# Opening of an attention and expert kernel reordered: x and projection weights first, expert weights prepared inside the loop a step later

## What was changed

The loads of the query and key weights and of the gates move from SyncE's queue to ACT's, so that x and the context are first in SyncE's. The row statistics of the first group run on DVE ahead of the subtractions of the weights. Only the query, key and value weights are prepared before the pipeline; what the output projection, the gate, the router and `b2` need is prepared at the end of step -3 (`late_weights` on ACT, DVE and PE). In steps -3 and -2 the statistics of the next group are taken at chunk 7 instead of at the end of the step. The ACT work on a slice of the expert weights moves from the end of the step to chunks 9 and 10 of the next step, POOL's from before the second normalization of that step to after the scatter, and SyncE's load to the end of its step.

```diff
@@ SyncE
-            sp.dma_start(wraw[:, 0:2, :], wq.rearrange("(t p) n -> p t n", p=P)).then_inc(s_["w_in"], 16)
-            sp.dma_start(wraw[:, 2:4, :], wk.rearrange("(t p) n -> p t n", p=P)).then_inc(s_["w_in"], 16)
...
             load_x(Group(0))
-            sp.dma_start(gate[:, :], g2.partition_broadcast(P)).then_inc(s_["g_in"], 16)
-            sp.dma_start(bqk[:, 0, :], bq).then_inc(s_["bias_in"], 16)
-            sp.dma_start(bqk[:, 1, :], bk).then_inc(s_["bias_in"], 16)
+            sp.dma_start(bqk[:, 0, :], bq).then_inc(s_["bqk_in"], 16)
+            sp.dma_start(bqk[:, 1, :], bk).then_inc(s_["bqk_in"], 16)
+            sp.dma_start(wraw2[:, 0:2, :], wv.rearrange("(t p) n -> p t n", p=P)).then_inc(s_["w_in2"], 16)
...
-            sp.dma_start(wraw2[:, 0:2, :], wv.rearrange("(t p) n -> p t n", p=P)).then_inc(s_["w_in2"], 16)
-            sp.dma_start(wraw2[:, 2:4, :], wo.rearrange("(t p) n -> p t n", p=P)).then_inc(s_["w_in2"], 16)
+            sp.dma_start(wraw2[:, 2:4, :], wo.rearrange("(t p) n -> p t n", p=P)).then_inc(s_["w_in3"], 16)
...
@@ SyncE, step: behind the key images, ahead of send_max
-
-                    wait(sp, s_["ew_r8"], a.count(2))
-                    wait(sp, s_["ew_lo"], a.count(2))
-                    sp.dma_start(w1r[:, :], w1[:, ...]).then_inc(ew_in, 16)
-                    sp.dma_start(w2r[:, :], w2[:, ...]).then_inc(ew_in, 16)
...
@@ SyncE, step: last in the step
+                if a.real():
+
+                    wait(sp, s_["ew_r8"], a.count(2))
+                    wait(sp, s_["ew_lo"], a.count(2))
+                    sp.dma_start(w1r[:, :], w1[:, ...]).then_inc(ew_in, 16)
+                    sp.dma_start(w2r[:, :], w2[:, ...]).then_inc(ew_in, 16)
@@ POOL, step: behind ys, ahead of the second normalization; now behind the scatter, ahead of norm_scale and xn of the next group
-                if p.real():
-
-                    wait(pool, s_["ew_hi"], p.count(2, 2))
-                    g_.tensor_tensor(w1s[:, 1, ...], ..., ALU.subtract).then_inc(s_["ew_lo"], 1)
-                    g_.tensor_tensor(w2s[:, 1, ...], ..., ALU.subtract).then_inc(s_["ew_lo"], 1)
...
+                if p.real():
+
+                    wait(pool, s_["ew_hi"], p.count(2, 2))
+                    g_.tensor_tensor(w1s[:, 1, ...], ..., ALU.subtract).then_inc(s_["ew_lo"], 1)
+                    g_.tensor_tensor(w2s[:, 1, ...], ..., ALU.subtract).then_inc(s_["ew_lo"], 1)
                 if nxt.real():
@@ ACT
-            act.wait_ge(s_["g_in"], 16)
-            a_.activation(tg[:], gate[:], ACT.Tanh).then_inc(s_["tanh_done"], 1)
+            act.dma_start(wraw[:, 0:2, :], wq.rearrange("(t p) n -> p t n", p=P)).then_inc(s_["w_in"], 16)
+            act.dma_start(wraw[:, 2:4, :], wk.rearrange("(t p) n -> p t n", p=P)).then_inc(s_["w_in"], 16)
+            act.dma_start(gate[:, :], g2.partition_broadcast(P)).then_inc(s_["g_in"], 16)
             act.wait_ge(s_["w_in"], 32)
...
-            act.wait_ge(s_["bias_in"], 16 * 8)
+            act.wait_ge(s_["bqk_in"], 32)
             a_.activation(bqk8[:], bqk[:], ACT.Copy, scale=WS).then_inc(s_["w_hi"], 1)
...
+            def late_weights():
+                act.wait_ge(s_["g_in"], 16)
+                a_.activation(tg[:], gate[:], ACT.Tanh).then_inc(s_["tanh_done"], 1)
+                act.wait_ge(s_["bias_in"], 16 * 6)
+                a_.copy(bvb[:], bvc[:].unsqueeze(2).to_broadcast([P, KT, P])).then_inc(s_["bv_wide"], 1)
+                a_.activation(b2raw[:], b2raw[:], ACT.Copy, scale=WS).then_inc(s_["w_hi"], 1)
+                a_.activation(rw_raw[:], rw_raw[:], ACT.Copy, scale=WS).then_inc(s_["w_hi"], 1)
+                act.wait_ge(s_["w_hi"], 6)
+                a_.copy(b2hl[:, 0, :], b2raw[:]).then_inc(s_["b2_hi"], 1)
+                a_.copy(rw_s[:, 0, :, :], rw_raw[:]).then_inc(s_["b2_hi"], 1)
...
+                act.wait_ge(s_["bvwo_ready"], 1)
...
+                a_.copy(wo_s[:, 0, :, :], wraw2[:, 2:4, :]).then_inc(s_["w_hi"], 1)
...
@@ ACT, step
-                a, n1, g, f = s.plus(3), s.plus(1), s, s.plus(-1)
+                a, p, n1, g, f = s.plus(3), s.plus(2), s.plus(1), s, s.plus(-1)
                 for c in range(CHUNKS):
                     if g.real():
                         exp_chunk(g, c)
...
+                    if p.real() and c == 9:
+                        expert_raw(p)
+                    if p.real() and c == 10:
+                        expert_hi(p)
                     if f.real() and c in X2_AT:
                         x2_whole(a, f, 1 - X2_AT[c], X2_AT[c])
...
-                if a.real():
-
-                    expert_raw(a)
-                    expert_hi(a)
+                if s.off == -3:
+                    late_weights()
@@ DVE
             def carry(site):
 
-                v_.tensor_copy(carry_v[:, site:site + 1], tg[:, 0:1])
+                v_.memset(carry_v[:, site:site + 1], 0.0)
...
@@ DVE, step
+                    if nxt.real() and a.real() and not n1.real() and c == 7:
+                        next_stats(nxt)
...
-                if nxt.real():
-
-                    dve.wait_ge(x_in[nxt.par], nxt.halved(16, 16))
-                    wait(dve, s_["xn_done"], nxt.count(1))
-                    for b in range(GB):
-                        x_stats(b)
-                    stats_2(st1, mv1, "ln1_st", "ln1_mv", nxt, 0)
+                if nxt.real() and n1.real():
+                    next_stats(nxt)
+                if s.off == -4:
+                    next_stats(nxt)
+                    early_weights()
+                if s.off == -3:
+                    late_weights()
@@ PE
-            pe.wait_ge(s_["av_set"], 1)
-            pe.wait_ge(s_["bv_wide"], 1)
-            pe.wait_ge(s_["w_in2"], 32)
-            for t in range(KT):
-                last = t_.matmul(AV[0][:, 0:D], bvb[:, t, :], wraw2[:, 2 + t, :], start=(t == 0), stop=(t == KT - 1))
-            last.then_inc(s_["bvwo_ready"], 1)
             pe.wait_ge(s_["pool_set"], 1)
-            pe.wait_ge(s_["w_lo"], 5)
+            pe.wait_ge(s_["w_lo"], 3)
...
```

More of the change, by code:

```diff
@@ L239, in build @@
         M = [pb("M0"), pb("M1")]
-        names = """consts w_in w_in2 w_raw8 w_hi w_lo g_in tanh_done bias_in bv_wide bvwo_ready
+        names = """consts w_in w_in2 w_in3 bqk_in w_raw8 w_hi w_lo g_in tanh_done bias_in bv_wide bvwo_ready
         gb_a gb_done row_in pool_set av_set b2_hi b2_lo b2_rows
@@ L376, in step @@
                                      ).then_inc(k_out, 16)
-                    wait(sp, s_["ew_r8"], a.count(2))
-                    wait(sp, s_["ew_lo"], a.count(2))
-                    sp.dma_start(w1r[:, :], w1[:, a.count(SLICE * KT * H):a.count(SLICE * KT * H, SLICE * KT * H)]).then_inc(ew_in, 16)
-                    sp.dma_start(w2r[:, :], w2[:, a.count(SLICE * D):a.count(SLICE * D, SLICE * D)]).then_inc(ew_in, 16)
                 send_max(n1)
@@ L403, in step @@
                                  x[n1.count(GB):n1.count(GB, GB), :, :].rearrange("b p n -> p b n")).then_inc(xr_in[n1.par], 16)
+                if a.real():
+                    wait(sp, s_["ew_r8"], a.count(2))
+                    wait(sp, s_["ew_lo"], a.count(2))
+                    sp.dma_start(w1r[:, :], w1[:, a.count(SLICE * KT * H):a.count(SLICE * KT * H, SLICE * KT * H)]).then_inc(ew_in, 16)
+                    sp.dma_start(w2r[:, :], w2[:, a.count(SLICE * D):a.count(SLICE * D, SLICE * D)]).then_inc(ew_in, 16)
             schedule(step)
@@ L570, in step @@
                                               in_=x2[:, r.par, b, :], in_offset=None).then_inc(scat[r.par], 16)
+                if p.real():
+                    wait(pool, s_["ew_hi"], p.count(2, 2))
+                    o1, c1 = p.count(SLICE * KT * P), SLICE * KT * P
+                    g_.tensor_tensor(w1s[:, 1, o1:o1 + c1].rearrange("p (c u n) -> p c u n", u=2, n=H),
+                                     w1r[:].rearrange("p (c n) -> p c n", n=H).unsqueeze(2).to_broadcast([P, SLICE * KT, 2, H]),
+                                     w1s[:, 0, o1:o1 + c1].rearrange("p (c u n) -> p c u n", u=2, n=H),
+                                     ALU.subtract).then_inc(s_["ew_lo"], 1)
+                    o2, c2 = p.count(SLICE * D), SLICE * D
+                    g_.tensor_tensor(w2s[:, 1, o2:o2 + c2], w2r[:], w2s[:, 0, o2:o2 + c2],
+                                     ALU.subtract).then_inc(s_["ew_lo"], 1)
                 if nxt.real():
@@ L617, in _ @@
             a_.copy(wk_s[:, 0, :, :], wraw[:, 2:4, :]).then_inc(s_["w_hi"], 1)
-            act.wait_ge(s_["bias_in"], 16 * 8)
+            act.wait_ge(s_["bqk_in"], 32)
             a_.activation(bqk8[:], bqk[:], ACT.Copy, scale=WS).then_inc(s_["w_hi"], 1)
[L620 to L626, removed]
+            act.wait_ge(s_["w_hi"], 3)
+            act.wait_ge(s_["w_in2"], 16)
             scaled(wraw2[:, 0:2, :])
@@ L629, in _ @@
             a_.copy(wv_s[:, 0, :, :], wraw2[:, 0:2, :]).then_inc(s_["w_hi"], 1)
[L631 to L637, removed]
```

(57 more changed lines are left out.)

## The program it belongs to

```python
def _layernorm(x, axis=-1, eps=1e-05):
    m = jnp.mean(x, axis=axis, keepdims=True)
    v = jnp.var(x, axis=axis, keepdims=True)
    return (x - m) / jnp.sqrt(v + eps)

# attention of x (64, 128, 256) over y = ctx_768 (64, 128, 192)
q = (x @ wq + bq).reshape(B, Sq, H, D).transpose(0, 2, 1, 3)
k = (y @ wk + bk).reshape(B, -1, H, D).transpose(0, 2, 1, 3)
v = (y @ wv + bv).reshape(B, -1, H, D).transpose(0, 2, 1, 3)
scores = jnp.einsum('bhqd,bhkd->bhqk', q, k) / jnp.sqrt(jnp.asarray(D, x.dtype))
attn = jax.nn.softmax(scores, axis=-1)
out = jnp.einsum('bhqk,bhkd->bhqd', attn, v)
return out.transpose(0, 2, 1, 3).reshape(B, Sq, E) @ wo + bo

# feed-forward layer, E = 32 experts, hidden width 64
logits = x_flat @ router_w.T + router_b
routed_idx = jnp.argmax(logits, axis=-1)
h = jax.nn.relu(x_flat @ w1 + b1)             # for each expert
y = jax.nn.relu(h @ w2 + b2)
out_flat = y_all[routed_idx, jnp.arange(n)]

# together
x = x + jnp.tanh(g_xattn[0]) * xattn(_layernorm(x), ctx_768, ...)
x = x + jnp.tanh(g_ffn[0]) * ffn(_layernorm(x), ...)
```

## Baseline

| what | value |
|---|---|
| median of 3 runs | 789.05 us (784.16 to 789.19) |
| profiled execution, its time | 787.24 us |
| profiled execution, its span | 785.4 us |
| busy: TensorE (PE) matmul | 622.4 us, 79% |
| busy: DVE | 574.7 us, 73% |
| busy: ACT | 468.1 us, 60% |
| busy: POOL | 460.1 us, 59% |
| chain that ended last | PE 42%, issue 18%, DVE 16%, POOL 12%, ACT 6%, DMA 3% |
| load of a group of x, issue to landing | 7.5 us (median) |
| mean granted TensorE clock | 0.919 of full speed |

### Profiler output for the unedited kernel

One profiled execution on the slowest core, in us unless ns is written; L12 is line 12 of the kernel. 1 busy time (PEld: TensorE's weight loads), 2 busy tenths in 40 slices (PEclk: granted clock), 3 DMA queues, 4 the chain that ended last, 5 costly groups with the idle time before them and its releaser, 6 DMA issues.

```text
span 785.4 us, 22770 instructions
## 1 busy us (share of the span) xinstructions
PE 622.4 (79%) x7430; PEld 380.6 (48%) x7430; DVE 574.7 (73%) x1575; ACT 468.1 (60%) x996; POOL 460.1 (59%) x690
## 2 busy tenths in 40 slices
PE   1655899999999999999999998878414688898881
PEld 0322455665655655655655655555312355454540
DVE  3323778798898898898898887775443688888882
ACT  4222457667667667666666666456003588878882
POOL 3455446568768768768768764255421466656664
PEclk9966899999999999999999998999555799989996
DMA  4299577647758648658658646101044444444430
GB/s 128 93 187 193 127 201 188 145 157 196 158 169 200 167 158 203 153 174 203 147 175 205 152 118 124 56 30 58 20 134 159 132 146 136 136 134 133 140 97 0
DMA packets 77866, 110.55 MB, mean 141 GB/s; under 512 B 11558, under 2 KB 64443, under 8 KB 74688
## 3 DMA queue, kind: packets, MB, share of 16 engines
q1 hardware_dynamic: 70080, 92.23, 46.6%
q0 software_dynamic: 7680, 16.93, 6.4%
HBM read 70.68 MB, written 42.27 MB: 144 GB/s over the span
## 4 chain that ended last, share of the span: by engine, by line
PE 42%; issue 18%; DVE 16%; POOL 12%; ACT 6%; DMA 3%; POOLq 1%; SPq 1%; ACTq 0%; DVEq 0%
PE M L1177 11%; POOL out L590 8%; PE AV L1100 7%; PE S L1078 7%; PE M L1266 6%; DVE mx L815 5%; DVE xt L844 4%; DVE ot L922 3%; PE ST L1177 3%; POOL carry_p L463 2%; PE S L1205 2%; DMA w2r<-w 2%; ACT pt L643 2%; DVE st L886 2%; PE S L1249 1%
## 5 line engine op out<-in xcount | busy, mean ns | idle before, releaser
L815 DVE TENSOR_REDUCE mx<-S 128x4 f32<-128x512 f32 x256 | 170.9, 685 | 26.4 <-PE S L1078 24.5
L643 ACT ACTIVATE pt<-ST 128x512 f32<-128x512 f32 x256 | 150.3, 603 | 32.9 <-PE ST L1084 31.9
L1078 PE MATMUL S<-kstk,qstk 48*128 48x128 f16 x1024 | 102.6, 223 | 17.8 <-DVE mx L815 15.5
L1100 PE MATMUL AV<-pt,v 128*18 128x128 f32 x2048 | 104.6, 282 | 5.6 <-ACT pt L643 5.6
L1084 PE MATMUL ST<-qstk,kstk 49*128 49x128 f16 x1024 | 102.0, 221 | 0.5 <-ACT pt L643 0.5
L1078 PEld LDWEIGHTS S<-kstk,qstk 48*128 48x128 f16 x1024 | 58.7, 96 | 82.7 <-issue 47.6
L463 POOL TENSOR_TENSOR carry_p<-zero_e 128x1 f32<-128x1 f32 x97 | 23.1, 239 | 111.3 <-DVE posi L837 56.4
L1177 PE MATMUL ST<-qs,w1s 128*128 128x128 f16 x576 | 67.3, 235 | 9.9 <-issue 5.0
L569 POOL DMA_INDIRECT expert_rows<-x,posi x64 | 63.3, 989 | 17.2 <-issue 17.2
L744 ACT CAST qs<-S 128x256 f16<-128x256 f32 x96 | 35.7, 372 | 58.5 <-PE S L1290 57.3
L1290 PE MATMUL S<-ident,yin 128*128 128x128 f32 x192 | 41.0, 299 | 33.2 <-DVE yin L1002 24.3
(11 more groups left out here) (182 smaller groups left out, 1501.1 us busy)
## 6 DMA issues: line engine op xcount, KB each, us to landing
x<-expert_rows SPq DMA_DIRECT2D x96, 130.0 KB, 2.1
xin<-x SPq DMA_DIRECT2D x16, 512.0 KB, 7.5
yin<-ctx_t SPq DMA_DIRECT2D x16, 512.0 KB, 7.8
q_image<-qs SPq DMA_DIRECT2D x64, 128.0 KB
k_image<-ks SPq DMA_DIRECT2D x64, 128.0 KB
qstk<-q_image SPq DMA_DIRECT2D x32, 256.0 KB, 5.2
kstk<-k_image SPq DMA_DIRECT2D x32, 256.0 KB, 7.6
xres<-x SPq DMA_DIRECT2D x16, 512.0 KB, 6.4
```

What stands on the lines that cost most here:

```text
L643: a_.activation(pt[:, c % NPT, :], ST[c % 2][:], ACT.Exp, scale=0.25 / (WS * WS)).then_inc(s_["exp_done"], 1)
L815: v_.reduce_max(mx[:, b, CH * cc:CH * cc + CH], S[(c + 1) % 2][:].rearrange("p (h t) -> p h t", h=CH), X).then_inc(s_["s_max"], 1)
L1078: last = t_.matmul(S[(c + 1) % 2][:, cols], qstk[row:row + STACK, n1.tri, hp, tok], kstk[row:row + STACK, n1.tri, hp, tok], start=True, st ...
L1100: last = t_.matmul(AV[b % 2][32 * i:32 * i + VW, cc * P:(cc + 1) * P], v[:, g.tri, h:h + VW], pt[:, c % NPT, i * P:(i + 1) * P], start=Tru ...
```

## Measured

The edit cost 0.72% of the run time.

The changed kernel takes 793.52 us (median of 15 runs, 791.11 to 798.0), the kernel before 788.63 us beside it (15 runs, 783.23 to 791.97). The ratio is 1.0072, with a 95% interval of 1.0048 to 1.0096: 0.7% slower. The profiled execution took 793.25 us, with a span of 791.4 us against 785.4 us.

A forecast was written before the change was run, and what follows sets the result against it. Engine list order and loads were taken to pace the opening, and ACT, full at chunks 9 and 10, to delay each loop step's last exp. 789 - 15 + 22 = 796 us, range 778 to 806.

The forecast's parts named there:

- The sum: Whole kernel: 789 us before, minus 15 in the opening, plus 22 in the loop, giving 796 us.
- the likeliest class: Whole kernel: slower by more than 1%, chance 0.45, against 0.30 for within 1% and 0.25 for faster.
- The opening: Before the loop: x loaded first starts transposes near 15.5 us, 9 us gained, plus 6 us from early steps: minus 15.
- the further 6 us: Early steps: credit for the expert-slice wait (6.92 us) and ACT's work on the slice leaving their end.
- The limits named for them: Early steps: late weights fill ACT about 5 us, then loads and POOL's subtractions bind, so only 6 us more credited.
- The loop: Steps with exp and a slice: 13 of 14 lose 1.7 us each, 22 us in all.
- ACT's term: Chunks 9 and 10: 2.1 us of slice work, about half a microsecond idle, delays the last exp about 1.7 us.
- POOL's term: Loop steps: POOL's later normalization may cost a little more; no size given.
- The rival, 774 us: Loop: ACT's lag at chunks 9 to 11 absorbed by other TensorE and DVE work, opening's gain alone; faster had 0.25.

## Afterwards

### Why the prediction was right

**The main cause.** The change gains in the opening and loses more in the loop, because the preparation of each expert slice was moved from places where its engines idled to places where the next engine waits for them. At the old place, in the kernel before, POOL waited for DVE behind its two subtractions and ahead of its scatter, up to 4.06 us in this row of its timeline:

```profile
288.87 0.19 POOL L463 TENSOR_TENSOR carry_p<-zero_e 128x1 f32<-128x1 f32 x1 [4.06 <-DVE posi L837]
```

With ACT's slice work moved to the tail of the step, and POOL's subtractions behind the normalization of the next group (`xn`), both placements undone, the kernel took 774.16 us, against 793.52 us with the whole change and 788.7 us before. The two placements cost 19.4 us, and the rest of the change brings 14.6 us.

**The sum, forecast as 789 - 15 + 22 = 796 us, against 793.5 measured.** The time lies in the range of 778 to 806. The change in time was 0.7%, within 1%, to which the forecast gave 0.30; slower by over 1%, the likeliest class by the forecast, did not come, and the forecast's own sum, 0.9% slower, was not in it either.

**The opening: minus 15 us forecast, minus 14.6 us measured, in part by luck.** The forecast was 9 us for the first transposes and 6 us more for what leaves the early steps. First transposes were expected at 15.5 us and came at 13.40, 11.2 us earlier than before, since x was there for the statistics at 5.12 us rather than 9. POOL took part of that back: it was busy with its constants until 7.49 us, and the four operations of the normalization took 3.54 us in place of 2.17. At the second group the ACT copy behind the transposes comes 17.6 us earlier (30.48 for 48.13 us), so the further 6 us were right in size, with ACT's part of the late weights at 3.8 us (26.81 to 30.57) rather than 5. The limits named for them were real: of the two waits for an expert slice on the chain before (6.92 and 7.04 us) one is left, a step later and longer (10.17 us), and this load, ACT's work on the slice and POOL's subtractions stand on the chain of waits from 32.61 to 47.31 us. At the third group the copy comes 17.2 us earlier (52.76 for 70.00). By ACT's first copy of the row maxima, in step -1, the lead was 16.4 us, and 18.8 with both placements undone. Of these 18.8, more than the 15 forecast, step 0 gave back 2.9 us and the end of the kernel 1.1; the forecast had no such loss, and it brought the gain back to 14.8 us by the profile, 14.6 by the medians.

**The loss in step 0 was not in the sum.** From ACT's copy of the row maxima in step -1 to that in step 0 the changed kernel took 28.30 us against 23.82 before. Of these 4.5 us, 1.6 went with the two placements: with both undone, step 0 took 26.74 us. From 78 to 84 us, in that step, the granted clock was 0.53 in the changed kernel, close to the lower of its two levels (1.2 and 2.4 GHz), after stretches in which TensorE was partly idle (4.04 us busy out of 6 before it). Over the whole step the same 312 matmuls kept TensorE busy for 24.03 us at a granted clock of 0.85, against 21.31 us at 0.95 before. That is 2.7 us more; how much of the loss is the clock's was not tried by itself.

**The loop: plus 22 us forecast, plus 19.4 us measured for the two placements, and the step that was wrong in part is who pays.** The forecast put 1.7 us of each of 13 steps on ACT, and only said of POOL that its later normalization might cost a little more, without a number. The steady step measured, in us:

| | POOL's subtractions ahead of xn | behind xn |
|---|---|---|
| ACT's work at chunks 9 and 10 | 31.31 | 30.81 |
| ACT's work in the tail | 30.38 | 29.72 |

ACT's place costs 1.09 us when POOL's subtractions are behind xn (30.81 - 29.72) and 0.93 when they are ahead (31.31 - 30.38). POOL's place costs 0.50 us with ACT's work at chunks 9 and 10 (31.31 - 30.81) and 0.66 with it in the tail (30.38 - 29.72); there POOL's first subtraction also waits some 0.1 us for ACT's last cast. Together the two cost 1.59 us.

The loss falls on twelve steps, not thirteen: 18.3 us in steps 1 to 12 of the profile. With POOL's subtractions moved behind xn, so that ACT's place alone is left, 13.2 us of it remain, where the forecast had 22; the other 5.1 us are POOL's. The term for ACT was too large and the one for POOL was missing. That these two errors nearly cancel is luck. Two sizes were off, and the rows of the kernel before could have brought both closer:

- ACT's term was taken as 2.1 us of work less about half a microsecond of idle; that is 1.6, and was put as 1.7. But consecutive rows of ACT overlap: in the kernel before the cast at 298.42 with 0.62 us ends at 299.04, and the next starts at 298.94. In the chunk loop of the changed kernel the four operations take 1.87 us from start to start (310.68 to 311.51 and 312.45 to 313.49). The same overlap makes the room larger than the printed idle time: an exp after which ACT waits shows its full 0.60 to 0.63 us, where one in a full row takes 0.48 from start to start. From the exp of chunk 9 to the last exp 1.04 us were added, so the room was 0.83 us. The Trainium skill, page "ScalarE: Activation LUTs", section "What ACT_TABLE_LOAD costs", states that back-to-back ACTIVATEs overlap by about 93 ns; in this trace the exp at 310.20 with 0.59 us overlaps the ACTIVATE at 310.68 by 0.11 us.
- POOL's term has a price in rows of the kernel before: xn was complete at 298.43 us, and TensorE began its transposes at 300.06, a slack of 1.63 us. The two subtractions take 2.26 us (303.03 to 305.29). The difference is 0.63 us; measured were 0.50 and 0.66.

These are the rows of the kernel before, one of ACT, one of TensorE and three of POOL:

```profile
298.42 0.62 ACT L668 CAST w1s<-w1r 128x512 f16<-128x512 f32 x1
...
300.06 0.63 PE L1124 MATMUL M<-ident,xn 128*128 128x128 f32 x4
...
296.26 2.17 POOL L578 TENSOR_SCALAR xn<-xin,rs,ve 128x256 f32<-128x256 f32 x4
...
303.03 1.15 POOL L536 TENSOR_TENSOR w1s<-w1r,w1s 128x512 f16<-128x512 f32 x1
304.14 1.15 POOL L541 TENSOR_TENSOR w2s<-w2r,w2s 128x512 f16<-128x512 f32 x1
```

**The rival, 774 us, in which ACT's lag is absorbed.** It was wrong of the change as made: ACT at chunks 9 to 11 has no gap left, and the last exp comes 1.04 us later. It was right about the opening alone: 774.16 us was measured with both placements undone.

**What stays open.** With POOL's subtractions alone moved the kernel took 790.0 us, 3.5 less than the changed kernel; with ACT's work alone moved 788.4 us, 5.1 less; with both moved 19.4 less. In the steps they nearly add up (5.1 and 10.2 us of the profile's steps 1 to 12, 18.3 with both). Much of the rest was given back elsewhere. With ACT's work alone in the tail, step 0 lost 4.3 us: POOL's subtractions then waited for ACT ahead of the normalization that step 0 needs, and the granted clock over that step was 0.77, where the changed kernel has 0.85. With POOL's subtractions alone moved, the second loop gave back 3.8 of the 7.1 us by which that kernel led the changed one: from ACT's last copy of the row maxima, in step 14, to the end the profile has 265.84 us against 262.06, and one stretch of 50 us there has a granted clock of 0.72, where the changed kernel has 0.88. Why the clock was lower there was not tried. Each kernel has one profile, and the clock also differs between executions of one kernel: over 18 of the kernel before its mean lies between 0.897 and 0.924, and their times between 783.55 and 793.61 us, with the longer ones mostly at the lower clock.

### What to carry to other kernels

When work moves within an engine's ordered list, price it at its new place by two numbers from the trace: the time from start to start that it takes in a full row, and the slack between the end of what stands behind it and the moment its consumer can use that. Here the slack was 1.63 us on POOL and some 0.8 us on ACT, and 2.26 and 1.87 us were put in: about 0.6 and 1.0 us lost at each step. A gain in a prologue comes once, a loss in a loop at every step: 1.6 us in each of a dozen steps outweighed the 14.6 us that the opening brought.

### What was not expected of the hardware

In kernels whose second loop is the same, stretches of low TensorE clock lay at different places in it. For the same 50 us of the second loop (90 to 140 us after ACT's last copy of the row maxima, in step 14), these rows are from the windows of three kernels; columns: window, its length, busy us of PE, PEld, DVE, ACT and POOL, granted clock, DMA share, GB/s. First the changed kernel:

```profile
619.30:669.30 50.00, 42.87 (x299) 25.08 (x299) 41.90 (x138) 39.18 (x108) 30.31 (x40) 0.88 0.45 133
```

with POOL's subtractions behind the normalization:

```profile
612.30:662.30 50.00, 44.52 (x280) 27.50 (x280) 39.43 (x129) 37.04 (x102) 28.83 (x38) 0.72 0.43 127
```

and with ACT's work in the tail:

```profile
612.10:662.10 50.00, 42.77 (x310) 25.04 (x310) 44.07 (x144) 40.80 (x112) 32.39 (x42) 0.95 0.47 136
```

None of the edits touches this loop. At 0.72 the window holds 280 matmuls, at 0.95 it holds 310. The kernel before has 0.95 in this stretch, and the kernel with both edits 0.78. Each is one profiled execution, so it is not shown whether the edits or the single execution put the low clock there.
